# New order of the steps on three engines, one list per feed-forward unit, and A's real parts transferred first

### What does this kernel compute?

```python
def _L0_tok_ref(log_dt, inv_A_real, A_imag, B_ri, C_ri, L):      # C_ri is the input x
    dtA = (-exp(inv_A_real) + 1j * A_imag) * dt[:, None]
    dA = (1.0 + dtA / 2) / (1.0 - dtA / 2)
    V = exp(log(dA)[:, :, None] * arange(L))                     # powers of dA, L = 256
    return 2.0 * einsum('chn,hnl->chl', C * B[None], V).real     # (32, 256, 256)

def attn(x):
    kvr = layernorm(x, g1, b1) @ W_tm                            # 256 x 768
    k, v, r = split(kvr, 3)                                      # each mixed with the step before
    y = wkv(time_decay, time_first, k, v)                        # a recurrence over the steps
    x = x + sigmoid(r) * y
    xn = layernorm(x, g2, b2)
    kk = xn @ W_cm * cmk4 + xp4 * (1.0 - cmk4)                   # 256 x 1024
    rr = sigmoid(xn * cmr + xp * (1.0 - cmr))
    return x + rr * (square(relu(kk)) @ W_cp)                    # 1024 x 256

def ffn(x):
    h = silu(x @ w1.T * s1) * (x @ w2.T * s2)                    # 256 -> 1024
    h = gelu(h @ h1.T * sh1)                                     # 1024 x 1024
    h = gelu(h @ h2.T * sh2)                                     # 1024 x 1024
    return h @ w3.T * s3                                         # 1024 -> 256

h = tok(x);  h = layernorm(h + attn(h));  return layernorm(h + ffn(h))
```

### What was edited?

`stages`, `straight` and `of_half` are gone. Each of ScalarE, VectorE and TensorE has an opening in another order, then `first_unit` and `second_unit`, written out. The matrices, vectors and numbers that each step works on are the same. Beside the order:

- `a_re` is transferred as the first of ScalarE's queue instead of the third of SyncE's; `exponentials` waits for 3 transfers instead of 5, and the two others (`aim`, `bm`) have semaphores of their own, waited for where they are first used. The wait for `cin` moves into `weigh(0)`.
- ScalarE has one more table set, EXP_TANH, used twice in the opening.
- `b_relu` waits for `cm_offsets` on VectorE, and `a_kvr_prev` for `s4_x(n, 1)`.
- `warm`, 56 matmuls whose result nobody reads, stands ahead of `o_tok` instead of behind `s4_tok(0, 1)`; `cm_offsets` on TensorE stands behind `o_kvr` instead of ahead of `o_tok`.

The diff, cut to its core (most of the units' lists are left out):

```diff
             for t in range(2):
                 eng.dma_start(EX[t * NS:(t + 1) * NS, 0], log_dt[t:t + 1, :].broadcast_to([NS, QX])).then_inc(ld_w, 16)
-            eng.dma_start(EX[:, 1], a_re).then_inc(ld_w, 16)
...
-            eng.dma_start(aim[:], a_im).then_inc(ld_w, 16)
-            eng.dma_start(bm[:], b_ri).then_inc(ld_w, 16)
+            eng.dma_start(EX[:, 1], a_re).then_inc(ld_w, 16)
+            eng.dma_start(aim[:], a_im).then_inc(ld_im, 16)
+            eng.dma_start(bm[:], b_ri).then_inc(ld_b, 16)
             eng.dma_start(prm[:], par).then_inc(ld_prm, 16)
...
             def b_relu(n, i):
 
+                eng.wait_ge(offsets_vec.sem, offsets_vec.value("cm", 0))
                 eng.wait_ge(mix_pe.sem, mix_pe.value(f"cm{i}", n))
...
+                check_next()
+                check_next()
+                check_next()
+                check_next()
+                check_next()
+                check_next()
+                keep_rows()
+                check_next()
                 check_next()
                 decay_rows()
                 check_next()
-                keep_rows()
                 check_next()
                 check_next()
                 check_next()
                 check_next()
                 check_next()
                 o_x()
+                check_next()
+                a_x(0, 0)
                 s4_x(0, 0)
-                a_x(0, 0)
-                check_next()
                 o_sq()
                 s4_x(0, 1)
-                check_next()
-                check_next()
-                o_prev()
+                tables(LN_EXP)
+                o_rstd()
                 check_next()
                 a_sq(0, 0)
-                tables(LN_EXP)
-                o_rstd()
                 a_rstd(0, 0)
+                o_prev()
                 a_x(1, 1)
-                check_next()
-                check_next()
-                check_next()
-                tables(GELU)
-                o_sig()
-                check_next()
                 a_copy(0, 0)
                 check_next()
-                a_copy(0, 1)
-                tables(LN_EXP)
                 a_decay(0, 0)
                 check_next()
+                a_copy(0, 1)
+                check_next()
                 a_log_sum(0, 0)
+                tables(EXP_TANH)
+                o_sig()
+                a_factors(0, 0)
+                a_tanh_r(0, 0)
+                check_next()
                 s4_x(1, 0)
-                a_factors(0, 0)
-                tables(GELU)
-                a_tanh_r(0, 0)
+                a_tanh_y(0, 0)
                 s4_x(1, 1)
-                a_tanh_y(0, 0)
+                tables(LN_EXP)
+                a_sq(1, 1)
+                a_rstd(1, 1)
+                b_sq(0, 0)
                 check_next()
-                a_sq(1, 1)
-                check_next()
-                check_next()
-                tables(LN_EXP)
-                a_rstd(1, 1)
+                b_rstd(0, 0)
+                a_copy(1, 0)
+                b_relu(0, 0)
+                a_copy(1, 1)
+                a_decay(1, 1)
+                b_square(0, 0)
+                b_prev(0, 0)
+                a_log_sum(1, 1)
                 a_x(2, 0)
                 check_next()
-                b_prev(0, 0)
-                b_sq(0, 0)
-                check_next()
-                a_copy(1, 0)
-                b_rstd(0, 0)
-                s4_x(2, 0)
-                a_decay(1, 1)
-                a_copy(1, 1)
-                a_log_sum(1, 1)
-                b_relu(0, 0)
-                b_square(0, 0)
-                a_factors(1, 1)
                 b_relu(0, 1)
-                tables(GELU)
-                b_tanh_r(0, 0)
-                a_tanh_r(1, 1)
                 b_square(0, 1)
                 b_relu(0, 2)
                 b_square(0, 2)
+                a_factors(1, 1)
+                tables(GELU)
+                a_tanh_r(1, 1)
+                b_tanh_r(0, 0)
+                b_relu(0, 3)
                 a_tanh_y(1, 1)
+                s4_x(2, 0)
+                b_square(0, 3)
                 s4_x(2, 1)
-                b_relu(0, 3)
-                b_square(0, 3)
+                tables(LN_EXP)
                 a_sq(2, 0)
-                tables(LN_EXP)
                 a_rstd(2, 0)
                 b_sq3(0, 0)
                 b_sq(1, 1)
                 b_rstd3(0, 0)
                 b_rstd(1, 1)
                 a_copy(2, 0)
-                b_prev(1, 1)
-                a_copy(2, 1)
                 b_relu(1, 0)
                 b_square(1, 0)
                 b_relu(1, 1)
+                b_square(1, 1)
+                b_prev(1, 1)
+                a_x(3, 1)
                 a_decay(2, 0)
-                b_square(1, 1)
+                a_copy(2, 1)
                 b_relu(1, 2)
                 b_square(1, 2)
                 a_log_sum(2, 0)
+                tables(EXP_TANH)
                 b_relu(1, 3)
                 b_square(1, 3)
-                tables(GELU)
                 b_tanh_r(1, 1)
+                a_factors(2, 0)
+                a_tanh_r(2, 0)
+                b_sq3(1, 1)
                 tables(LN_EXP)
-                a_factors(2, 0)
-                b_sq3(1, 1)
                 b_rstd3(1, 1)
+                tables(SILU)
+                a_tanh_y(2, 0)
                 s4_x(3, 0)
                 s4_x(3, 1)
-                tables(SILU)
 
             opening()
-            straight(stages)
-            tables(LN_EXP)
-            for n in UNITS[-1]:
-                d_sq(n, n % 2)
-            for n in UNITS[-1]:
-                d_rstd(n, n % 2)
+            first_unit()
+            second_unit()
...
-                eng.wait_ge(ld_w, 16 * 5)
+                eng.wait_ge(ld_w, 16 * 3)
...
             def first_power(n):
 
                 q0, m = pairs(n)
+                if n == 0:
+                    eng.wait_ge(su_pool, 4)
                 if n >= 2:
...
+                exponentials()
+                roots()
+                inputs()
+                begun(0)
+                fours(0)
+                eights(0)
+                products("pw", 0, 16)
+                tables_soon()
+                finished("pw", 0)
+                low_weights(0)
+                mid_weights(0)
+                products("zb", 0, 16)
+                tm_offsets()
+                finished("zb", 0)
+                fold_tm()
                 first_power(1)
-                tm_offsets()
+                o_sum()
                 products("pw", 1, 1)
+                sums("pw", 1, 1)
+                products("pw", 1, 2)
+                o_center()
+                sums("pw", 1, 2)
                 weigh(1)
-                sums("pw", 1, 1)
-                cm_offsets()
-                products("pw", 1, 2)
-                o_sum()
-                sums("pw", 1, 2)
+                products("pw", 1, 4)
+                o_sum_sq()
+                sums("pw", 1, 4)
                 weighed(1)
-                products("pw", 1, 4)
-                o_center()
-                sums("pw", 1, 4)
-                fold_tm()
                 products("pw", 1, 8)
                 sums("pw", 1, 8)
-                o_sum_sq()
                 products("pw", 1, 16)
-                fold_cm()
+                o_norm()
                 finished("pw", 1)
-                o_norm()
+                a_norm(0, 0)
+                a_scale(0, 0)
                 square_products(1, R)
                 products("zb", 1, 4)
-                a_norm(0, 0)
                 square_sum(1, R)
                 sums("zb", 1, 4)
                 square_products(1, 2 * R)
-                a_scale(0, 0)
+                o_mix()
                 products("zb", 1, 8)
                 square_sum(1, 2 * R)
+                wkv_max(0, 0)
                 sums("zb", 1, 8)
-                o_mix()
+                wkv_drop(0, 0)
...
+            def first_unit(lows):
+
+                c_w(0, 0, lows)
+                c_w(0, 1, lows)
+                a_mean(3, 1)
+                c_w(0, 2, lows)
+                b_mean(2, 0)
+                c_w(0, 3, lows)
+                c_w(0, 4, lows)
+                c_w(0, 5, lows)
+                c_w(0, 6, lows)
+                c_w(0, 7, lows)
+                c_k(0, 0, 0, lows, range(FT - 1))
...
+                tm_offsets()
                 spread_rows()
-                tm_offsets()
-                cm_offsets()
+                warm()
                 o_tok()
                 s4_tok(0, 0)
                 o_mean()
                 s4_tok(0, 1)
-                warm()
-                a_mean(0, 0)
                 o_var()
                 a_kvr_prev(0)
+                a_mean(0, 0)
                 a_var(0, 0)
                 o_kvr()
+                cm_offsets()
                 a_kvr(0, 0, 0)
                 a_kvr(0, 0, 1)
                 a_kvr(0, 0, 2)
                 s4_tok(1, 0)
                 s4_tok(1, 1)
                 a_mean(1, 1)
```

(287 more changed lines are left out.)

592 lines of the change are left out of this document (144 added, 448 removed).

### Where does the old version spend its time?

One profiled execution on the slowest core, in us unless ns is written; L12 is line 12 of the kernel. 1 busy time (PEld: TensorE's weight loads), 2 busy tenths in 40 slices (PEclk: granted clock), 3 DMA queues, 4 the chain that ended last, 5 costly groups with the idle time before them and its releaser, 6 DMA issues.

```text
span 389.3 us, 6248 instructions; the slowest of 8 cores (386.1 to 389.3 us)
## 1 busy us (share of the span) xinstructions
PE 335.8 (86%) x2422; PEld 280.6 (72%) x2422; DVE 235.0 (60%) x538; ACT 199.6 (51%) x352; POOL 102.4 (26%) x135
## 2 busy tenths in 40 slices
PE   0662989468999999777999999999999999999972
PEld 0662978437988888665788888888887788888851
DVE  2999978998985894639765695442446620120035
ACT  1542796987594556542880375831162553453412
POOL 9700000400000000014640054441133855535210
PEclk9955996957999999969899999999999999999995
DMA  7986256494000000001351025351230565431001
GB/s 159 338 265 168 62 173 234 161 308 150 3 2 2 1 1 2 5 2 56 108 163 54 2 65 151 110 162 47 63 108 0 154 194 156 128 125 54 2 0 54
DMA packets 11375, 38.80 MB, mean 100 GB/s; under 512 B 1360, under 2 KB 1872, under 8 KB 11344
## 3 DMA queue, kind: packets, MB, share of 16 engines
q0 software_dynamic: 6048, 22.02, 19.0%
q1 hardware_dynamic: 4864, 16.13, 13.1%
q10 hardware_dynamic: 432, 0.23, 0.4%
HBM read 37.33 MB, written 1.05 MB: 99 GB/s over the span
## 4 chain that ended last, share of the span: by engine, by line
PE 74%; DVE 13%; ACT 5%; DMA 4%; issue 2%; SPq 0%; DVEq 0%; ACTq 0%
PE wide L1944 50%; PE bank L1944 24%; DMA st<-w_ffn 2%; DMA EX<-a_re 1%; DVE tz L1155 1%; ACT L545 1%; DVE pw L1154 1%; DVE EQ L1096 1%; ACT st L553 1%; DVE zb L1154 1%; DVE zb L1184 1%; DVE pw L1183 1%; DVE pw L1184 0%; ACT e L688 0%; ACT rw L701 0%
## 5 line engine op out<-in xcount | busy, mean ns | idle before, releaser
L498 POOL TENSOR_TENSOR G<-gt,G 128x512 fp32r<-128x512 f32 x32 | 41.8, 1307 | 136.7 <-DVE G L1583 118.1
L1944 PE MATMUL wide<-G,ring 128*128 128x512 f32 x256 | 61.8, 397 | 0.0
L1944 PE MATMUL wide<-H,ring 128*128 128x512 f32 x256 | 61.7, 397 | 0.0
L1944 PEld LDWEIGHTS wide<-H,ring 128*128 128x128 f32 x256 | 48.1, 188 | 10.1
L1944 PEld LDWEIGHTS wide<-G,ring 128*128 128x128 f32 x256 | 48.0, 188 | 10.1
L1944 PE MATMUL wide<-hx,ring 128*128 128x512 f32 x128 | 35.6, 440 | 5.3 <-DVE hx L1571 4.3
L553 ACT ACTIVATE st<-st 128x1024 uint16<-128x1024 uint16 x22 | 29.3, 1346 | 18.7 <-DMA st<-w_ffn 18.5
L507 POOL DMA_DIRECT2D ring<-w_ffn x40 | 22.7, 571 | 53.6 <-PE wide L1944 53.3
L1944 PEld LDWEIGHTS wide<-hx,ring 128*128 128x128 f32 x128 | 26.5, 212 | 13.5 <-ACT xw L606 4.7
L1944 PE MATMUL bank<-xn,wcs 128*128 128x256 f32 x128 | 31.5, 379 | 0.0
L792 ACT ACTIVATE G<-wide,prm 128x512 fp32r<-128x512 f32 x16 | 11.0, 690 | 39.4 <-PE wide L1944 39.4
(11 more groups left out here) (246 smaller groups left out, 587.1 us busy)
## 6 DMA issues: line engine op xcount, KB each, us to landing
ring<-w_ffn POOLq DMA_DIRECT2D x40, 512.0 KB, 3.7
st<-w_ffn SPq DMA_DIRECT2D x22, 512.0 KB, 5.7
wcs<-w_cs SPq DMA_DIRECT2D x1, 2048.0 KB, 17.6
W<-w_ffn POOLq DMA_DIRECT2D x2, 512.0 KB, 6.7
out<-hres SPq DMA_DIRECT2D x4, 256.0 KB, 2.0
W_tm<-w_tm SPq DMA_DIRECT2D x1, 768.0 KB, 10.3
cin<-c_in SPq DMA_DIRECT2D x1, 516.0 KB, 6.6
bm<-b_ri ACTq DMA_DIRECT2D x1, 129.0 KB, 4.1
```

What stands on the lines that cost most here:

```text
L498: eng.tensor_tensor(split_to(u, i, 1), gt[:, i % 2, 0:width(u)], split_to(u, i, 0), ALU.subtract).then_inc(*ffn_pool.step(f"l{i}"))
L1944: return eng.matmul(out_, w, x, start=start, stop=stop, **kws)
```

### What were the times without the change?

| | |
|---|---|
| time, median of 3 | 390.2 us |
| profiled execution, span of its slowest core | 389.3 us |
| spans of the 8 cores in it | 386.1 to 389.3 us |
| TensorE busy | 335.8 us (86%) |
| VectorE busy | 235.0 us (60%) |
| ScalarE busy | 199.6 us (51%), of it 29.5 us in 23 table loads |
| GpSimd busy | 102.4 us (26%) |
| chain that ended last | PE 74%, DVE 13%, ACT 5%, DMA 4% |

### Did it help?

The edit cost 2.9% of the run time.

The changed kernel took 401.9 us (median of 4 runs, 399.75 to 403.35) against 390.0 us for the kernel before on the same chip; the ratio is 1.0289, 95% interval 1.0265 to 1.0312. It is 11.3 us slower (2.89% of 390.4 us), where 384 us was predicted. The profiled execution, the shortest of the four (399.75 us), spans 398.0 us on its slowest core, against 389.3 us; so the traces hold 8.7 of the 11.3 us.

A forecast was written before the change was run, and what follows sets the result against it. The prediction took VectorE as the bound up to about 97 us, then TensorE. Its terms, 2 + 4 - 2.5 + 4 + 2, came to 9.5 us, of which it kept 6, for 384 us, range 377 to 391.

The forecast's parts named there:

- cm_offsets on the path: Opening, ahead of the first kvr: about 4 us at full clock, much under VectorE's norm; 2 to 3 us lost.
- VectorE starts 2 us earlier: Start of the kernel: a_re first in another queue and two transfers fewer to wait for; some 2 us gained.
- Warming matmuls in an idle stretch free 4 us: Opening: 56 warming matmuls, 6.43 us between chunk 0's products and mean, moved into idle time; about 4 us gained.
- The channel mix starts earlier, worth 4 us: Before 97 us: wkv steps of chunk 0 ahead of chunk 2's powers, two table loads fewer; 4 us gained.
- The unit's entry gives 2 us: Entry to the first feed-forward unit: new lists win little more than its gap, 3.4 of 40 us; 2 us taken.
- The strongest way to the other side: ScalarE's opening: fourteenth check near 44 us at about 2 us per piece, 6 us late, 394 us; slower 0.16.

### Why was the prediction wrong?

The prediction was 384 us, range 377 to 391, with 0.75 for faster; the kernel is 11.3 us slower, ratio 1.0289 (1.0265 to 1.0312). Two terms of its sum failed: the wait behind 14 checks ahead of o_x stood in it at nothing, and moved alone it cost 8.8 us; cm_offsets on the path stood in it at 2 to 3 us, and taken off the path alone it gave 8.0 us.

**The main cause.** Two moves in the opening put waits on the one chain that everything hangs on. First, ScalarE now examines 14 pieces of the feed-forward weights, not 7, ahead of copying x_first. The pieces come through three buffers as fast as transfers land, so the copy came at 48.82 us instead of 38.00; VectorE waited 11.01 us for it and TensorE 10.84 us. Seven such checks moved in the old kernel, and nothing else, cost it 8.8 us (ratio 1.0225, 1.0191 to 1.0258). With the checks put back in the changed kernel, it was 8.8 us faster. Second, the 32 matmuls of cm_offsets stood between o_kvr and the first kvr (the matmuls that give k, v and r of chunk 0), and took 6.97 us there. Moved into an idle stretch, with the 14 checks left as they were, they made the kernel 8.0 us faster. With both moves undone, the warming matmuls and the rest of the start of TensorE's list put back as well, and the checks spread so that none holds back the copy of k, the kernel took 389.7 us, 12.3 us less than the changed kernel and at a ratio of 0.9973 (0.9957 to 0.9990) to the one before. What the warming matmuls' new place costs by itself was not run.

The point at which ScalarE copies k of chunk 0 shows how the two work on one chain, and why the gains don't add up:

| kernel | k copied, us | channel mix's first mean, us | ratio to before |
|---|---|---|---|
| before | 63.80 | 88.21 | 1 |
| before, 7 checks moved ahead of o_x | 73.26 | 97.47 | 1.0225 |
| changed | 77.18 | 102.49 | 1.0289 |
| changed, checks put back | 69.93 | 96.66 | 1.0064 |
| changed, offsets in the idle stretch | 70.22 | 96.05 | 1.0083 |
| changed, checks and start of TensorE's list back, five checks just ahead of k | 67.48 | 95.85 | 1.0067 |
| the same, three checks just ahead of k | 63.56 | 92.72 | 0.9973 |

In the fourth and fifth rows one cause is gone and k is 7 us earlier. In the sixth both are gone, but two checks that wait for their pieces hold the copy back to 67.48 us. Only in the last is k where it was before. In the changed kernel 13.4 of the 14.3 us that its first mean is late are there already at the copy of k.

**Step by step.**

- *VectorE starts 2 us earlier, as a_re is transferred first.* True at the start, 5.59 us for 7.77; the first product that TensorE needs was ready only 0.9 us earlier (36.61 for 37.55 us), and that was lost at once in the wait for x_first.
- *Warming matmuls in an idle stretch free 4 us.* They left the path, running from 26.98 us on in idle time, but then TensorE idled for 10.84 us and the granted clock fell to 0.69 and 0.63, against 0.93 and 0.88 in the same windows (39 to 50 and 50 to 78 us) of the kernel before. So nothing of the 4 us shows. The idle stretch is not all of it: with the checks put back TensorE waited for no longer than 3.27 us at a time from 37 to 57 us, and the clock was still 0.62 from 50 to 78 us; with the start of TensorE's list put back as well it was 0.82.
- *The offsets on the path cost 2 to 3 us: about 4 us of work at full clock, much of it under VectorE's norm.* This term was mis-sized twice. VectorE's norm hid none of it: xn was ready at 64.91 us, 0.1 us after the offsets began. And they ran at the low clock, 6.97 us instead of the 3.73 us that they took straight behind the products of chunk 0 when moved there. Taking them off the path gave 8.0 us.
- *The channel mix starts earlier, worth 4 us.* This step failed in sign. In the kernel with both moves undone, k is copied as early as before (63.56 for 63.80 us), yet the mean of the channel mix starts at 92.72 us instead of 88.21: the new order loses 4.5 us there. VectorE did deliver earlier, its x1w being ready at 86.95 us instead of 88.16; but TensorE, whose list has chunk 1 ahead of that mean, was late. It waited 5.64 us for the powers of chunk 1, which VectorE has behind wkv_max and so behind the copy of k, and then stood 5.01 us with no wait named, where it stood 0.30 us in the kernel before. With those powers ahead of wkv_max both were gone, but the mean stayed at 92.61 us, as TensorE then waited 10.10 us for ScalarE. So this swap alone doesn't mend it; which of ScalarE's steps to move was not tried. In the changed kernel itself, where k comes late, this costs only 0.9 us (25.3 us from the copy of k to the mean, 24.4 before).
- *The unit's entry gives 2 us.* Right in kind and too small: from the first matmul of unit 0 to the first on G 18.19 us instead of 24.43, which is 6.2 us gained. 2.9 us of it are waits that are gone (TensorE was busy for 21.53 of the 24.43 us, and for all of the 18.19); the rest is work done in less time, at a granted clock of 0.85 instead of 0.80, and this the prediction had left out. The entry explains why the kernel with both moves undone is level with the kernel before, in spite of the 4.5 us: 6.7 us won in the entry (17.72 us there), 4.5 us lost ahead of the channel mix, and 1.7 us more from the first G to the end (199.1 for 197.4 us), whose cause stays open.
- *The strongest way to the other side.* It named the mechanism that came: 14 checks ahead of o_x, the fourteenth near 44 us, 6 us late. The error was to leave it out of the sum and give it little weight, though the rows before showed the seventh check waiting for its piece at 30.22 us. Its size was short as well: from the seventh check (30.34 us) to the fourteenth (47.53 us) it took 2.5 us a piece and not 2, and x_first was 10.8 us late.

The matmuls of x_first were done before 37 us, and ScalarE copied it at 48.82 us, right behind the fourteenth check. Trainium skill, PSUM — Partial Sum Buffer, section Engine vs sequencer instructions: the queues of ScalarE and VectorE are strictly first in, first out. By that rule nothing behind a waiting check can overtake it, and this trace agrees.

### What carries over to other kernels?

An order of steps is worth no more than the arrival times that it assumes: background work whose pace a transfer sets (here one piece in about 2.5 us, through three buffers) belongs behind the steps that others wait for, or where its piece has surely landed, and not simply where its engine is idle. Find the one chain that feeds the saturated stretch, here x_first, the first kvr, the copy of k, the first mean, and price each step put ahead of it at its full time and at the clock that will hold there (here 6.97 or 3.73 us for the same work). When undoing one suspected cause and then another give the same gain and both no more, look in the trace at the common point where they meet before calling either the whole.

### What did the runs show that I had not expected?

- The same 32 matmuls of one column took 6.97 us where TensorE had idled for 10.84 us some 15 us earlier, and 3.73 us straight behind the products of chunk 0. The idle stretch is not needed for it: with the checks put back the longest wait of TensorE in the 20 us before them was 3.27 us, and they took 6.97 us too. The 56 warming matmuls took 9.21 us at 26.98 us, with TensorE idle for 4.39 us before, and 6.43 us in the kernel before.
- In the changed kernel, and in each of the six made from it, TensorE shows a gap of 4.5 to 5.0 us between the last matmul of the opening and the first of unit 0, for which the profile names nothing to wait for (4.55 us in the changed kernel, "issue"). There the program takes one of two branches, for weights with and without low bits. The kernel before branches there too, but a wait of 4.35 us for hx stands in the same place, under which such a gap would not show. The Trainium skill, Runtime: NRT & Kernel Launch, section Instruction fetch mechanics, has a taken branch to code outside the window already fetched stall on fetching it. By that rule the trace agrees in kind; no run here took the branch away. And a gap like it, 3.0 to 5.4 us without a wait named, stands in the changed kernel and in five of the six made from it inside the product of chunk 1, where nothing branches, so the branch may not be the whole cause.
- From the first mean of the channel mix to the first matmul of unit 0 it took 78.6 to 79.6 us in all nine kernels, whether the order was old or new: the order made no difference to the length of that stretch.
